# Decoder layer: self-attention staged by head group and half of the queries, instead of by head group

**Trace summary.** The page is one execution under the profiler, slowest core; times in us unless marked ns, Lnnn a source line. Parts: engine busy times, 40 slices in busy tenths (PEclk is TensorE's granted clock), DMA queues, the critical chain, the costliest instruction groups (busy, mean ns, idle before and its releaser), DMA issues.

```text
span 543.3 us, 10565 instructions
## 1 busy us (share of the span) xinstructions
PE 436.6 (80%) x4240; PEld 229.2 (42%) x4240; DVE 366.9 (68%) x715; ACT 235.2 (43%) x411; POOL 77.7 (14%) x79
## 2 busy tenths in 40 slices
PE   5447727999999999899996899867899899963361
PEld 3211205554555655455554476555333343412131
DVE  2759996888798888587885421044366756658695
ACT  2301104545555555454452566603586675720340
POOL 2323240000200002000020000003304324211001
PEclk9667767999999999899998999977799999985565
DMA  5697800000000000000000000000000000000001
GB/s 126 169 186 180 205 12 1 2 2 2 2 1 1 3 1 2 1 2 2 2 1 1 2 2 2 2 1 0 7 2 0 13 10 7 13 2 0 1 1 40
DMA packets 10985, 13.74 MB, mean 25 GB/s; under 512 B 4892, under 2 KB 8573, under 8 KB 10365
## 3 DMA queue, kind: packets, MB, share of 16 engines
q1 hardware_dynamic: 10941, 13.11, 10.2%
HBM read 10.91 MB, written 2.20 MB: 24 GB/s over the span
## 4 chain that ended last, share of the span: by engine, by line
PE 65%; DVE 15%; issue 13%; ACT 3%; POOL 2%; DMA 1%; POOLq 0%; DVEq 0%; SPq 0%; ACTq 0%
PE ps L1579 12%; PE ps L1438 10%; PE ps L1543 10%; PE ps L1551 7%; PE ps L1667 6%; PE ps L1677 5%; DVE half_max L1067 4%; PE ps L1548 3%; ACT probs L856 2%; DVE q_rows L1128 2%; PE ps L1444 1%; DVE x_den_rec L1333 1%; ACT xp L904 1%; PE ps L1450 1%; PE ps L1405 1%
## 5 line engine op out<-in xcount | busy, mean ns | idle before, releaser
L856 ACT ACTIVATE probs<-ps 128x512 f32<-128x512 f32 x256 | 138.0, 597 | 128.7 <-PE ps L1551 70.1
L1091 DVE TENSOR_REDUCE half_max<-ps 128x1 f32<-128x512 f32 x192 | 120.5, 683 | 21.3 <-PE ps L1438 21.1
L1438 PE MATMUL ps<-k_rows,q_rows 120*128 120x512 bf16 x256 | 91.1, 418 | 9.1 <-DVE half_max L1067 8.6
L1579 PE MATMUL ps<-probs,v_ext 128*32 128x512 f32 (+4 forms) x960 | 71.1, 403 | 1.2 <-ACT probs L856 1.2
L1551 PE MATMUL ps<-q_rows,k_rows 120*128 120x256 bf16 (+6 forms) x368 | 66.9, 284 | 0.0
L1280 DVE TENSOR_TENSOR p_sum<-p_sum,xp 128x2048 f32<-128x2048 f32 x19 | 44.2, 2326 | 20.6 <-ACT xp L904 20.6
L1543 PE MATMUL ps<-q_blk,pe_win 128*64 128x64 f32 x1472 | 54.5, 230 | 0.0
L1543 PEld LDWEIGHTS ps<-q_blk,pe_win 128*64 128x64 f32 x1472 | 49.9, 143 | 4.6 <-issue 1.8
L1438 PEld LDWEIGHTS ps<-k_rows,q_rows 120*128 120x128 bf16 x256 | 22.0, 101 | 49.9 <-DVE half_max L1067 18.8
L1551 PEld LDWEIGHTS ps<-q_rows,k_rows 120*128 120x128 bf16 x368 | 30.9, 99 | 25.2 <-ACT probs L856 8.2
L904 ACT ACTIVATE xp<-ps,tile_bias,rn_ctx 128x512 f32<-128x512 f32 x48 | 33.4, 776 | 14.6 <-PE ps L1667 11.1
(11 more groups left out here) (188 smaller groups left out, 499.9 us busy)
## 6 DMA issues: line engine op xcount, KB each, us to landing
k_rows<-k_parts_d SPq DMA_DIRECT2D x12, 216.2 KB
q_rows<-q_parts_d SPq DMA_DIRECT2D x4, 576.0 KB
k_rows<-in_onehot_dram SPq DMA_DIRECT2D x4, 432.4 KB
k_parts_d<-k_part SPq DMA_DIRECT2D x3, 288.2 KB, 3.0
cx<-in_ctx_dram SPq DMA_DIRECT2D x18, 48.0 KB, 1.7
q_parts_d<-q_part SPq DMA_DIRECT2D x3, 256.0 KB, 3.0
w_ffn<-in_w_ffn_dram SPq DMA_DIRECT2D x1, 768.0 KB, 4.7
xT<-in_xT_dram SPq DMA_DIRECT2D x1, 512.0 KB
```

What stands on the lines that cost most here:

```text
L856: act.activation(probs[:, J % 2, c * CHUNK:(c + 1) * CHUNK], ps[:, SCORE_BANKS[n % len(SCORE_BANKS)], :], ACT.Exp).then_inc(scores_used, 1)
L1091: dve.tensor_reduce(half_max[:, u, c:c + 1], src, AX.X, ALU.max).then_inc(side_used, 1)
L1438: return pe.matmul(out, qr(hg, u // NT, u % NT * P, P), kr(hg, u // NT, c * 512, 512), start=True, stop=True)
L1579: mm = pe.matmul(out, v_ext[:, J, g, :], rhs, start=(J == 0 and all(p[1] // 512 != bank for p in pieces[:x])), stop=True, skip_group_check ...
```

**Timings so far.**

| | us |
|---|---|
| measured, median of 3 runs (lowest to highest) | 546.47 (544.51 to 546.7) |
| the profiled execution, its own time | 545.07 |
| its span in the profile | 543.3 |
| busy: TensorE, VectorE, ScalarE, GpSimd | 436.6, 366.9, 235.2, 77.7 |

**Reference program.**

```python
qkv = q @ in_proj_weight.T + in_proj_bias
...
qh = qh / math.sqrt(d)
scores = jnp.einsum('bhid,bhjd->bhij', qh, kh)
pos = jnp.arange(l)
rel = jnp.clip(pos[None, :] - pos[:, None], -K, K) + K
bias_r = jnp.einsum('bhid,rd->bhir', qh, rel_pe)
bias = jnp.take_along_axis(bias_r, jnp.broadcast_to(rel[None, None], (b, h, l, l)), axis=-1)
attn = jax.nn.softmax(scores + bias, axis=-1)
out = jnp.einsum('bhij,bhjd->bhid', attn, vh)
```

**Change tried.** Self-attention is done in eight stages: stage s is head group s // 2 and queries 512 * (s % 2) to 512 * (s % 2) + 511. Each stage runs over the 8 key tiles with 4 chunks of 512 columns for a tile. Only stage 0 is prepared in the open (16 of the 32 query units of a group, 40 jobs in place of 80); stages 1 to 7 are prepared by side jobs in the stage before. `const_rows`, the far bias on GpSimd and `rows_job` act on half of a group's units, and the rows of a stage are one job in place of two. `probs` has four buffers of half the size. `v_ext` is doubled, so that two groups have their values placed. A stage's outputs fill one of the two output banks by turns, and a stage waits only for the copy of the stage two before. All value products of a tile stand together in the order of TensorE, where they were cut in two.

```diff
-FIRST_JOBS = 5 * UNITS // 2
-BIAS_DONE = FIRST_JOBS - 2 * SET
-QUERY_JOBS = 2 * G
+HSET = NT // 2
+FIRST_JOBS = 5 * UNITS // 4
+QUERY_JOBS = G
 CHUNK = 512
-NCH = G * S // CHUNK
+NCH = G * CHUNK // 512
+NBUF = 4
...
+def half_units(c):
+    return [g * NT + c * HSET for g in range(G)]
 def first_plan():
     plan = []
-    for u in range(0, UNITS, SET):
+    for u in half_units(0):
         plan += [("bias", u + n, 0) for n in range(0, SET, 2)]
         plan += [("max", u + n, c) for n in range(SET) for c in range(2)]
...
-    for hg in range(1, NG):
-        for u in range(0, UNITS, SET):
-            plan += [("bias", hg, u + n, 0) for n in range(0, SET, 2)]
+    for s in range(1, STAGES):
+        sets = half_units(s % 2)
+        for u in sets:
+            plan += [("bias", s, u + n, 0) for n in range(0, SET, 2)]
             for n in range(SET):
-                plan += [("max", hg, u + n, c) for c in range(2)]
-                if u + SET == UNITS:
-                    plan.append(("query", hg, n, 0))
-            if u == 0 and hg > 1:
-                plan += [("query", hg - 1, g, 1) for g in range(G)]
-        plan += [("rows", hg, w, 0) for w in range(2)]
-    plan += [("query", NG - 1, g, 1) for g in range(G)]
+                plan += [("max", s, u + n, c) for c in range(2)]
+                if u == sets[-1]:
+                    plan.append(("query", s, n, 0))
+        plan.append(("rows", s, 0, 0))
     return plan
...
 def tile_order(T):
-    pieces = [("value", T - 1, x) for x in range(len(value_plan((T - 1) % NT)))] if T else []
-    slots = [("slot", T, s) for s in range(len(slot_plan(0)))] if T < NG * NT else []
-    cut = len(pieces) // 2
-    return slots[:2] + pieces[:cut] + slots[2:4] + pieces[cut:] + slots[4:]
+    pieces = [("value", T - 1, x) for x in range(len(value_plan((T - 1) % NT, (T - 1) // NT % 2)))] if T else []
+    if T == TILES:
+        return pieces
+    plan = slot_plan(T % NT, T // NT % 2)
+    slots = [("slot", T, s) for s in range(len(plan))]
+    cut = next(n for n in range(len(plan) + 1) if len({p[0] for slot in plan[:n] for p in slot}) >= len(SCORE_BANKS))
+    return slots[:cut] + pieces + slots[cut:]
...
-    needs = {}
-    for hg in range(1, NG):
-        needs[first_of[hg * NT]] = job_place("rows", hg)
-        needs[first_of[hg * NT + 3]] = job_place("query", hg, 1)
+    needs = {first_of[s * NT]: job_place("rows", s) for s in range(1, STAGES)}
...
-        v_ext = sbs("v_ext", [P, NT, G, 32], F32)
+        v_ext = sbs("v_ext", [P, 2, NT, G, 32], F32)
-        probs = sbs("probs", [P, 2, NCH * CHUNK], F32)
+        probs = sbs("probs", [P, NBUF, NCH * 512], F32)
...
             def copy_rows(s, src):
+                hg, c = s // 2, s % 2
+                qr = q_rows[:, hg * G * S:(hg + 1) * G * S].rearrange("r (w g i) -> r w g i", w=2, g=2)
                 for g in range(2):
-                    h = hg * G + 2 * w + g
-                    ins = dve.tensor_copy(q_rows[0:CROWS, h * S:(h + 1) * S], src.bitcast(BF16)[CPITCH * g:CPITCH * g + CROWS, :])
+                    ins = dve.tensor_copy(qr[0:CROWS, :, g, c * CHUNK:(c + 1) * CHUNK],
+                                          src.bitcast(BF16)[CPITCH * g:CPITCH * g + CROWS, :].rearrange("r (w i) -> r w i", w=2))
...
             def value_piece(T, x):
                 if x == 0:
                     pe.wait_ge(scores_used, (T + 1) * NCH)
                     if J == 0:
                         pe.wait_ge(v_ext_ready, hg + 1)
-                        pe.wait_ge(o_copied, hg + 1)
+                        if stage >= 2:
+                            pe.wait_ge(o_copied, stage - 1)
```

More of the change, by code:

```diff
@@ L75, with near_range, score_plan @@
 MASKED = 1.0e30
[L78 to L87, removed]
+def near_range(J, c):
+    a, b = c * CHUNK, (c + 1) * CHUNK
+    lo, hi = max(a, P * J - KREL), min(b, P * J + P + KREL)
+    return (lo, hi) if lo < hi else (a, a)
+def score_plan(J, c):
+    lo, hi = near_range(J, c)
     plan = []
@@ L93, in score_plan @@
         for g in range(G):
-            plan.append((pos // S, pos % S // 512, pos % 512, "near", g, lo + t0 * B16, n))
+            plan.append((pos // 512, pos % 512, "near", g, lo + t0 * B16, n))
     pos = (hi - lo) * G
     for g in range(G):
-        for a, b in ((0, lo), (hi, S)):
+        for a, b in ((c * CHUNK, lo), (hi, (c + 1) * CHUNK)):
             i = a
@@ L100, in score_plan @@
                 n = min(b - i, 512 - pos % 512)
-                plan.append((pos // S, pos % S // 512, pos % 512, "far", g, i, n))
+                plan.append((pos // 512, pos % 512, "far", g, i, n))
                 i += n
                 pos += n
-    halves = [range(max(0, P * J + w * HALF - KREL), min(S, P * J + (w + 1) * HALF + KREL), B16) for w in range(2)]
+    halves = [range(max(lo, P * J + w * HALF - KREL), min(hi, P * J + (w + 1) * HALF + KREL), B16) for w in range(2)]
     for pair in zip_longest(*halves):
@@ L109, in score_plan, with far_column, value_plan @@
                 pos = (i - lo) * G
-                plan.append((pos // S, pos % S // 512, pos % 512, "bias", w, i, 1))
+                plan.append((pos // 512, pos % 512, "bias", w, i, 1))
     return plan
[L114 to L130, removed]
+def far_column(J, c, g, i):
+    lo, hi = near_range(J, c)
+    width = CHUNK - (hi - lo)
+    i = i - c * CHUNK
+    return (hi - lo) * G + g * width + (i if i < lo - c * CHUNK else i - (hi - lo))
+def value_plan(J, c):
+    lo, hi = near_range(J, c)
+    return [(kind, a, b - a) for kind, a, b in (("near", lo, hi), ("far", c * CHUNK, lo), ("far", hi, (c + 1) * CHUNK)) if a < b]
+STAGES = 2 * NG
+TILES = STAGES * NT
 UNITS = G * NT
 SET = 4
-FIRST_JOBS = 5 * UNITS // 2
-BIAS_DONE = FIRST_JOBS - 2 * SET
-QUERY_JOBS = 2 * G
+HSET = NT // 2
+FIRST_JOBS = 5 * UNITS // 4
+QUERY_JOBS = G
 CHUNK = 512
-NCH = G * S // CHUNK
+NCH = G * CHUNK // 512
+NBUF = 4
 SCORE_BANKS = (0, 1, 2)
@@ L177, in nat_plan, with job_place @@
     return [("nat", hg, i, 0) for i in range(NT) for hg in range(NG - 1)]
[L180 to L191, removed]
-def tile_order(T):
-    pieces = [("value", T - 1, x) for x in range(len(value_plan((T - 1) % NT)))] if T else []
-    slots = [("slot", T, s) for s in range(len(slot_plan(0)))] if T < NG * NT else []
-    cut = len(pieces) // 2
-    return slots[:2] + pieces[:cut] + slots[2:4] + pieces[cut:] + slots[4:]
+def job_place(kind, s):
+    return max(k for k, job in enumerate(side_plan()) if job[:2] == (kind, s)) + 1
@@ new lines, in slot_plan @@
+def slot_plan(J, c):
+    plan = score_plan(J, c)
+    biased = sorted({p[0] for p in plan if p[2] == "bias"})
+    slots = [[p for p in plan if p[0] in biased]] if biased else []
+    return slots + [[p for p in plan if p[0] == n] for n in range(NCH) if n not in biased]
+def tile_order(T):
+    pieces = [("value", T - 1, x) for x in range(len(value_plan((T - 1) % NT, (T - 1) // NT % 2)))] if T else []
[5 more added lines that the diff above has]
+    return slots[:cut] + pieces + slots[cut:]
@@ L203, in main_plan @@
 def main_plan():
     out = []
-    for T in range(NG * NT + 1):
+    for T in range(TILES + 1):
         for what, tile, x in tile_order(T):
+            J, c = tile % NT, tile // NT % 2
             if what == "slot":
-                for p in slot_plan(tile % NT)[x]:
-                    n = p[6] * (B16 if p[3] == "near" else 1)
-                    out.append((p[3] == "bias", tile, p[0] * 2 + p[1], NS_BIAS if p[3] == "bias" else max(NS_LEAST, n * NS_COLUMN)))
+                for p in slot_plan(J, c)[x]:
+                    n = p[5] * (B16 if p[2] == "near" else 1)
+                    out.append((p[2] == "bias", tile, p[0], NS_BIAS if p[2] == "bias" else max(NS_LEAST, n * NS_COLUMN)))
@@ L212, in main_plan @@
             else:
-                out.append((True, tile, -1, G * value_plan(tile % NT)[x][2] * NS_COLUMN))
+                out.append((True, tile, -1, G * value_plan(J, c)[x][2] * NS_COLUMN))
     return out
 NS_COLUMN = 0.4167
-NS_BIAS = 29.0
+NS_BIAS = 32.0
 NS_LEAST = 56.0
-NS_TURN = 115.0
+NS_TURN = 130.0
 NS_THROUGH = 225.0
@@ L224 @@
 NS_NAT = 132.0
-NS_CONST = 4000.0
-NS_COPY = 1230.0
+NS_CONST = 2500.0
+NS_COPY = 690.0
 RUN_IDLE = 600.0
@@ L237, in timetable @@
     last_of = {(m[1], m[2]): i for i, m in enumerate(main)}
-    bias_end = {m[1]: i for i, m in enumerate(main) if m[0] and m[2] >= 0}
     first_of = {}
@@ L270, in timetable @@
                 if job[0] == "rows":
-                    ready = max(ready, rows_at if job[2] else vector + NS_CONST)
-                if (job[0], job[2], job[3]) == ("query", 0, 1):
-                    ready = max(ready, free[job_place("rows", job[1]) - 1])
+                    ready = max(ready, vector + NS_CONST)
                 start = max(pe, ready)
@@ L289, in timetable @@
                     tiled = False
-                if job[0] == "rows" and job[2] == 0:
-                    vector = rows_at = vector + NS_CONST
+                if job[0] == "rows":
```

(135 more changed lines are left out.)

54 lines of the change are left out of this document (26 added, 28 removed).

**Predicted.** VectorE was taken to bound the open preparation and TensorE the attention. From 546.5 us, 21 and 4 came off, 7 for moved work and 4 for boundaries came on: 532.5 us, predicted as 532, range 524 to 542.

**After the run.** Run time went up by 1.7%.

The changed kernel takes 555.44 us (median, 554.36 to 556.41) against 546.59 us for the kernel before on the same chip: a ratio of 1.0172, with a 95% interval of 1.0144 to 1.0201. The profiled execution has a span of 552.6 us.

The account below looks back on a forecast made before the run.

Parts of the forecast that it names:

- the open part: Open preparation before the attention: halving its 42.1 us takes 21 us off, and the hand-over after it about 4 more.
- the moved work: Half a group more of side jobs in the attention: estimated 12 us of TensorE work, fourth group 6 to 7 us longer.
- the price of a boundary: Between stages: seven boundaries in place of three, 1.5 us for each of four more, 6 us, less some 2 us.
- The way to the other side: VectorE, 84% busy in the groups, late at every boundary: seven stalls of 5 us plus moved work, about 554 us; slower 0.09.
- the 2 us of the output copy: At the stage boundaries: some 2 us come off because a stage no longer waits for the output copy.

**Why the prediction was wrong.**

The prediction was 532 us, 524 to 542, with 0.85 for faster. Measured: 555.44 against 546.59 us, slower by 1.7%.

**The main cause.** Each of the eight stages can only start when its constants have been made by VectorE, turned by TensorE and copied by VectorE (the handover), and with just one of the two halves of the first group prepared in the open, the preparation runs without any lead. So TensorE stands still for 2.8 to 3.7 us at each of the seven boundaries between stages, 23.4 us in all, where it stood still for 7.8 us before; and it runs at half clock at each, which costs 15.6 us more. With the handover of stages 1 to 7 left out the kernel took 514.9 us, 40.5 less; with idle matmuls in the waits, which leave the handover as long as it is but keep the clock, 539.86 us; with both halves prepared in the open, so that there is a lead and no wait is left, 532.85 us.

**Right: the open part.** The prediction said that the halved open preparation and its hand-over give back 21 + 4 us. The first scores started 26.3 us sooner.

**Right in its effect: the moved work.** It put the matmuls moved into the attention at 12 us and their effect there at 6 to 7. Against the run with both halves open the attention is 305.2 - 259.6 = 45.6 us longer; waits (23.4) and clock (15.6) are 39 of these, so about 7 are left for the work. The run without the handover agrees: it has the moved work and is 3.3 us longer in the attention (262.9) than the run with both halves open, though it lacks 4.3 us of transposes; together 7.6 us. The 12 us itself was too high: at full clock the moved matmuls are about 8 us of TensorE's busy time (259.1 + 4.3 - 255.4).

**Wrong: the price of a boundary, the step that failed.** The prediction took 1.5 us for each of four more boundaries, because a stage has half of the constants and two row copies in place of four, and left the three old ones as they were. It scaled a wait for row copies that the trace of before showed, and gave the wait for constants no term, as they were hidden at the boundaries that it read. At the first boundary before, the constants began at 143.93 us, the transposes at 148.93 and the scores at 152.52, and TensorE had work of the old group nearly all that time. After, they begin at 92.39 us, and TensorE runs out of old work at about 93.5. So three boundaries became seven with most of the handover open: 23.4 us of waits in place of 7.8, where the prediction added 6 less 2. The trace of before had the whole price at its third boundary, 4.8 us of waits just after the window that the prediction read (in brackets the idle time before, and what ended it):

```profile
143.93 0.19 DVE L1114 TENSOR_TENSOR key_max<-half_max 128x32 f32<-128x32 f32 x1
...
148.93 1.07 PE L1455 MATMUL ps<-identb,r_part 128*128 128x128 bf16 x16
...
290.85 1.07 PE L1455 MATMUL ps<-identb,r_part 128*128 128x128 bf16 x16 [2.30 <-DVE r_part L1120]
294.45 0.82 PE L1548 MATMUL ps<-q_rows,k_rows 120*128 120x128 bf16 x8 [2.53 <-DVE q_rows L1128]
```

**Missing: the clock.** No term of the sum had it. The trace of before had the sign: behind its second boundary, after a wait of 2.41 us, 40 bias products took 2.76 us that took 1.62 behind the first, after a wait of 0.53. The changed kernel has 37.4 us at half clock at its boundaries, and with the waits filled it was 15.6 us faster. The Trainium skill, page TensorE: Matmul & The Clock Gate, section "HAM oscillation — how this bites in real kernels", prices such stretches at half of their length; by it the 37.4 us would cost an estimated 18.7 us. The filled waits measured 15.6, and the measurement decides.

**Added up against the kernel before,** the attention is 35.7 us longer: 15.6 us more of waits, about 7 of moved work, and 27.2 us more at half clock (37.4 - 10.2), which I estimate at 11 us from the 15.6 that 37.4 us cost. That is 34 of the 35.7.

**The way to the other side,** which the prediction named as the strongest, had it nearly whole: VectorE comes late at every boundary, seven stalls of 5 us and 554 us. Being slower had a chance of 0.09. Measured are (23.4 + 15.6) / 7 = 5.6 us. Its sum was not written out: 546.5 - 21 - 4 + 7 + 35 is 563.5, and 554 comes out only when three old waits of 2.4 us and the 2 us of the output copy are taken off. So the near hit of 554 on 555.44 is luck in part: it named no clock, and its stalls measured 3.3 us of waiting and 2.2 us of clock each. Its reason was in the rows as well: VectorE at 84% in the groups. After, a stage gives VectorE 30.4 us of work, and TensorE would run a stage in 32.4 us, as it did with both halves open. That is 94%, and the chain of constants, transposes and copies, in which each engine waits for the other, is in the stage too; that this is what leaves no room for a lead is argued from these numbers, not shown by a run. With both halves open, VectorE had 26.1 and 27.5 us in such stretches, as the work of six preparations was spread over seven stages. With half of stage 1 in the open (543.97 us) the lead lasted for three boundaries, and the full handovers came back at the last three.

**Not seen: eight stages with a lead are a gain.** The prediction took the stages as neutral but for 2 us. With the same open preparation as before, they bring 12.6 us (532.85 against 545.41 us). The attention takes 259.6 us in place of 269.5, and the 7.8 us of waits and the 10.2 us at half clock that the kernel before had at its boundaries are gone; they are enough for these 9.9 us, so no gain of the smaller stages beyond that is shown. The change as made gives this away, and more, by putting seven preparations into seven stages.

Left open: VectorE is idle for 305.2 - 222.2 = 83 us of the attention, and in 36.6 of these its maxima wait for TensorE's side products, whose places the timetable sets (behind the bars: busy us and mean ns, idle us before and what ended it):

```profile
L1101 DVE TENSOR_REDUCE half_max<-ps 128x1 f32<-128x512 f32 x224 | 142.4, 684 | 38.4 <-PE ps L1460 36.6
```

So its work would fit. Whether another order of the side jobs, the rows of a stage behind the first jobs of the next, hides the handover with half of the group in the open was not tried.

**What to carry to other kernels.**

A wait that is small in a trace is no measure of the chain behind it: ask what the waiting engine was doing while the chain ran, and whether that work is still there when the stage is halved. When preparation is moved out of the open, compare its engine's work for one stage with the time of one stage, chain included; here it was 94%, every boundary stood open, and the count of boundaries multiplied it. Count a repeated idle time of TensorE with the half-clock stretch behind it, here 2.2 us (15.6 / 7) on top of 3.3 us of waiting.

**What the runs showed of the hardware.**

- Short idle times were enough to lose the clock. After the change it fell at seven boundaries of seven. At each, TensorE was idle for 1.7 to 2.4 us, ran twelve small products (eight at the last), and was idle for 1.1 to 1.6 us more. With idle matmuls in these waits, which left waits of at most 0.9 us, the clock was not lost once. At six of the seven boundaries it fell in or behind the second idle time. At the fifth it had fallen by the end of the first, of 1.71 us, and the eight transposes took 1.04 us; at the first boundary they took 0.62, behind an idle time of 1.72. So idle times of equal length went either way:

```profile
251.36 1.04 PE L1479 MATMUL ps<-identb,r_part 128*128 128x128 bf16 x8 [1.71 <-DVE r_part L1133]
```

- A single wait did it too. These are TensorE's products at the first two boundaries before the change:

```profile
152.52 0.40 PE L1548 MATMUL ps<-q_rows,k_rows 120*128 120x128 bf16 x4 [0.53 <-DVE q_rows L1128]
...
153.78 1.62 PE L1543 MATMUL ps<-q_blk,pe_win 128*64 128x64 f32 x40
...
221.27 0.51 PE L1548 MATMUL ps<-q_rows,k_rows 120*128 120x128 bf16 x8 [2.41 <-DVE q_rows L1128]
...
221.82 2.76 PE L1543 MATMUL ps<-q_blk,pe_win 128*64 128x64 f32 x40
```

  A wait of 2.41 us alone was followed by half clock; one of 1.32 us, at the fourth boundary with half of stage 1 in the open, was not.
- The record of the granted clock and the durations of the products agree in time. At the first boundary after the change the record has half clock from 97.5 to 100.9 us; the products are slow from 97.36 us and at full speed by 101.2 (0.38 us for a score product). A mean over a whole stage hides this: the stages of 39 us show 0.93 to 0.95.
